# Layer 2's one-hot matrices: built on GpSimd by compares, where they had come back from DRAM as bytes

## The chip, the cores and the metric

The kernel runs on one core of one Trainium2 chip. The metric is the device time of one execution in microseconds; the median of three runs of the kernel before is 1989.32 us.

## The reference, cut to what matters

Two layers of a graph network over 100,000 nodes of 96 features and 50,000 edges that are sorted by destination, then a residual sum and a layer norm over each node:

```python
def _egnn_conv(x, src, dst, edge_attr, W_msg, W_edge, W_root, b):
    msg = x[src] @ W_msg + edge_attr @ W_edge
    agg = jax.ops.segment_max(msg, dst, num_segments=x.shape[0])
    agg = jnp.where(jnp.isneginf(agg), 0.0, agg)
    return agg + x @ W_root + b
c1 = jax.nn.leaky_relu(_egnn_conv(X, src, dst, edge_attr, W1_msg, W1_edge, W1_root, b1))
c2 = jax.nn.leaky_relu(_egnn_conv(c1, src, dst, edge_attr, W2_msg, W2_edge, W2_root, b2))
x = _layernorm(x + c2, axis=-1)
```

## The kernel before

It is written by hand for five engines, each with its own program, tied together by semaphores. Each layer has two stages.

**The edge phase.** For each of 98 groups of 512 edges, GpSimd gathers the source rows by indirect DMA (L359), TensorE transposes and multiplies them, VectorE runs a segmented maximum scan, and the result of each of 391 chunks of 128 edges is held in SBUF (the tile hold). Beside this, node tiles are multiplied by the root weights and stored to the DRAM tensor root.

**The merge.** The maxima have to be added to their nodes' rows. The core makes a list of T = 1172 steps; a step is one matmul (L535, two records each in the trace) of a one-hot matrix of 128x128 with a held chunk, added into a PSUM slot of one block of 128 nodes. Steps go in 147 batches of 8 (BATCH), the last with 4. The one-hot matrix of step t says which edge of the chunk ends at which node of the block: element (p, n) is 1 where the place `rel[p, t]` equals n. The tile rel holds one column of places for each step, the tile count the row 0 to 127 on all partitions, both in bf16. The tile onehot has two buffers (NS = 2) of 8 matrices in f32, so that batch k may be made when TensorE is done with batch k - 2 (semaphore stepped).

ScalarE seeds the PSUM slots from root (L641) and evacuates them (L655); a batch is let go only when its slots are seeded (semaphore seeded, with a count read from the tile open_words). In layer 1 the evacuated rows are stored as the nodes of layer 2. In layer 2 VectorE and ScalarE finish each of the 49 superblocks of 2048 nodes (function finish): leaky ReLU (L917), residual sum (L920), statistics in 16 pieces (L922), small steps (L930 to L936), and the scaling, 3 of 16 pieces on VectorE (L940) and 13 on ScalarE (L696). SyncE then stores the superblock. Three output buffers and two buffers of x let the stages run apart by that much.

**Where the one-hot matrices come from.** In layer 1 VectorE makes each batch with one compare of two broadcast inputs (one_hots, L902). GpSimd turns that batch into bytes (L375) and stores two batches with one DMA to the DRAM tensor onehot_bytes (L379). In layer 2 GpSimd loads the bytes of a batch (L391, a ring of four in the tile keep, which is free by then) and casts them to f32 into onehot (L404, semaphore grown), for which TensorE waits. VectorE's layer 1 compare also waits until GpSimd has read the buffer (semaphore shrunk), and SyncE waits for the byte stores before it lets layer 2's gathers go (semaphore ready).

The diff touches the program of GpSimd, the merge on TensorE, one_hots on VectorE, and one wait on SyncE.

Of the kernel before, what the change touches and what calls it, by code (L numbers as in the profile page):

```python
# [8 lines left out]
U8 = mybir.dt.uint8  # L9
ALU = mybir.AluOpType  # L10
ACT = mybir.ActivationFunctionType

P = 128
# [3 lines left out]
DMA = 16  # L17
# [7 lines left out]
BATCH = 8  # L25
RING = 8
NS = 2
UB = 8
EDGE_RING = 4
# [9 lines left out]
def gnn(nc, x, src, dst, edge_attr, weights, out):  # L39
# [17 lines left out]
    T = CH + NB - 1  # L57
    NBATCH = -(-T // BATCH)
# [7 lines left out]
    with ExitStack() as ctx:  # L66
# [3 lines left out]
        def sem(name):  # L70
            return ctx.enter_context(nc.semaphore(name))

        def sems(name, n=2):
            return [sem(f"{name}{i}") for i in range(n)]
# [3 lines left out]
        nodes_1 = nc.dram_tensor("nodes_1", (NSB * SBN, D), F32, kind="Internal").ap()  # L78
        keep_dram = nc.dram_tensor("keep_row", (E,), BF16, kind="Internal").ap()

        onehot_dram = nc.dram_tensor("onehot_bytes", (-(-NBATCH // 2), P, 2 * BATCH * P), U8, kind="Internal").ap()

        def table(a, s):
            return a[s * SBN:(s + 1) * SBN, :].rearrange("(p j) d -> p (j d)", j=RI)

# [6 lines left out]
        onehot = sb("onehot", [P, NS, BATCH, P], F32)  # L92
        keep = sb("keep", [P, EDGE_RING, GE], BF16)
# [6 lines left out]
        rel = sb("rel", [P, T], BF16)  # L100
# [18 lines left out]
        nodes_out = [arena[:, UNIT_RING * UW + i * SW:UNIT_RING * UW + (i + 1) * SW] for i in range(3)]  # L119
        x_in = [arena[:, UNIT_RING * UW + (3 + i) * SW:UNIT_RING * UW + (4 + i) * SW] for i in range(2)]  # L120
        assert HG == UG and BATCH == 2 * C and NODE_RING == 2 * NS and EDGE_RING == 4
        BW = BATCH * P
        bytes_out = x_in[0][:, 0:BW].bitcast(U8).rearrange("p (i n) -> p i n", i=2)
        bytes_back = keep[:].rearrange("p i n -> p (i n)").bitcast(U8).rearrange("p (i n) -> p i n", n=BW)


        flat = hold_all[:]
# [22 lines left out]
        ones = scratch(1)  # L150
        chunk_row = scratch(TP)
        place_row, place_i, chunk_i = scratch(TP), scratch(TP, I32), scratch(TP, I32)
        NPAIR = -(-NBATCH // 2)
        end_row, open_row, open_i = scratch(2 * NSB), scratch(NBATCH), scratch(NBATCH, I32)
        src_a, src_b = scratch(NE * C, I32), scratch(NE * C, I32)

# [13 lines left out]
            "ones_set", "turned", "scaled", "et_done", "em_full", "scanned", "eb_full", "held"))  # L170
        block_in, nt_full, nt_scaled, nt_done = sems("block_in", UNIT_RING), sem("nt_full"), sem("nt_scaled"), sem("nt_done")
        no_full, root_read, root_stored = sem("no_full"), sem("root_read"), sems("root_stored", UNIT_RING)
        primed, made, shrunk, grown, opened = (sem(n) for n in ("primed", "made", "shrunk", "grown", "opened"))
        bytes_stored, bytes_in = sems("bytes_stored"), sems("bytes_in", EDGE_RING)
        stepped, seeded, evacuated = sems("stepped"), sems("seeded"), sems("evacuated")
        root_back, nodes_stored = sems("root_back", UNIT_RING), sems("nodes_stored", 3)
        x_back, vec_2, var_done, dev_done, norm_set = sems("x_back"), sem("vec_2"), sem("var_done"), sem("dev_done"), sem("norm_set")
# [46 lines left out]
        def _(sp):  # L224
# [96 lines left out]
                    load_root(0, h + 8)  # L321
            for k in range(3):
                sp.wait_ge(nodes_stored[k], 2 * DMA * ((NSB + 2 - k) // 3))
            for i in range(2):
                sp.wait_ge(bytes_stored[i], DMA * ((NPAIR + 1 - i) // 2))
            sp.sem_inc(ready, 1)
            edge_phase(1)
            load_roots(1, 0)
# [16 lines left out]
        @block.gpsimd  # L345
        def _(pool):
            nc.gpsimd.memset(ident[:], 0.0).then_inc(counted, 1)
            pool.wait_ge(counted, 1)
            nc.gpsimd.affine_select(out=ident[:], in_=ident[:], compare_op=ALU.not_equal, fill=1.0, base=0,
                                    pattern=[[-1, P]], channel_multiplier=1).then_inc(ident_done, 1)  # L350
            nc.gpsimd.iota(steps_i, pattern=[[1, TP]], base=0, channel_multiplier=0).then_inc(counted, 1)
            nc.gpsimd.iota(number, pattern=[[P, KT]], base=0, channel_multiplier=1).then_inc(counted, 1)

            def gather(t):
                if t.o >= EDGE_RING:
                    pool.wait_ge(turned, max(t.o - EDGE_RING + 1, t.layer * NE))
                table_in, rows = (x, src_all) if t.layer == 0 else (nodes_1, src_perm)
                for i in range(C):
                    nc.gpsimd.indirect_dma_start(  # L359
                        out=gathered[t.ring][0:t.p, i, 0:D], out_offset=None, in_=table_in,  # L360
                        in_offset=bass.IndirectOffsetOnAxis(ap=rows[0:t.p, t.g * C + i:t.g * C + i + 1], axis=0),
                    ).then_inc(rows_in[t.ring], DMA)

            pool.wait_ge(src_in, DMA)
            for g in range(NE):
                if g == 8:
                    pool.wait_ge(rest_in, 2 * DMA)
                gather(EdgeGroup(0, g))
            for k in range(NBATCH):
                q, half = divmod(k, 2)  # L370
                if half == 0 and q >= 2:
                    pool.wait_ge(bytes_stored[q % 2], DMA * (q // 2))
                pool.wait_ge(made, k + 1)
                at = slice(half * BATCH * P, (half + 1) * BATCH * P)
                nc.gpsimd.tensor_copy(bytes_out[:, q % 2, at], onehot[:, k % NS, :, :].rearrange("p t n -> p (t n)")).then_inc(shrunk, 1)  # L375
                if half or k == NBATCH - 1:
                    pool.wait_ge(shrunk, k + 1)
                    upto = slice(0, at.stop)
                    nc.gpsimd.dma_start(onehot_dram[q][:, upto], bytes_out[:, q % 2, upto]).then_inc(bytes_stored[q % 2], DMA)  # L379
            for i in range(2):  # L380
                pool.wait_ge(bytes_stored[i], DMA * ((NPAIR + 1 - i) // 2))
            pool.wait_ge(ready, 1)
            pool.wait_ge(perm_made, 1)
            for g in range(NE):
                gather(EdgeGroup(1, g))

            def load_bytes(k):
                at = slice(k % 2 * BW, (k % 2 + 1) * BW)
                if k >= EDGE_RING:
                    pool.wait_ge(grown, k - EDGE_RING + 1)  # L390
                nc.gpsimd.dma_start(bytes_back[:, k % EDGE_RING, :], onehot_dram[k // 2][:, at]).then_inc(bytes_in[k % EDGE_RING], DMA)  # L391

            pool.wait_ge(scanned, 2 * NE)
            pool.wait_ge(no_full, 2 * NG)
            for k in range(EDGE_RING):
                load_bytes(k)
            for k in range(NBATCH):
                if k % 2 == 0:
                    pool.wait_ge(seeded[1], pool.value_load(open_words[0:1, min(k + 1, NBATCH - 1):min(k + 2, NBATCH)], min_val=1, max_val=NG))
                    pool.sem_inc(opened, 1)  # L400
                pool.wait_ge(bytes_in[k % EDGE_RING], DMA * (k // EDGE_RING + 1))
                if k >= NS:
                    pool.wait_ge(stepped[1], BATCH * (k - NS + 1))
                nc.gpsimd.tensor_copy(onehot[:, k % NS, :, :].rearrange("p t n -> p (t n)"), bytes_back[:, k % EDGE_RING, :]).then_inc(grown, 1)  # L404
                if k + EDGE_RING < NBATCH:
                    load_bytes(k + EDGE_RING)

        @block.tensor
        def _(pe):
# [110 lines left out]
            def merge(layer):  # L520
                pe.wait_ge(held, (layer + 1) * NE)
                pe.wait_ge(root_read, (layer + 1) * NG)
                for b in range(RING):
                    last = nc.tensor.matmul(bank[b], ident[:], flat[:, 0:512], start=True, stop=True)  # L524
                last.then_inc(primed, 1)
                for k in range(NBATCH):
                    n = min(BATCH, T - k * BATCH)
                    words = load_words(k * BATCH)
                    if layer == 0:
                        pe.wait_ge(made, k + 1)  # L530
                    else:
                        pe.wait_ge(grown, k + 1)
                    for i in range(n):
                        chunk_at, place_at = within(words[i] % WORD, (CH - 1) * D), within(words[i] >> 16, (RING * C - 1) * P)
                        nc.tensor.matmul(ps[:, bass.ds(place_at, P)], onehot[:, k % NS, i, :], flat[:, bass.ds(chunk_at, P)],  # L535
                                         start=False, stop=True, skip_group_check=True).then_inc(stepped[layer], 1)
# [169 lines left out]
        def _(dve):  # L706
# [188 lines left out]
            def one_hots():  # L895
                for k in range(NBATCH):
                    dve.wait_ge(seeded[0], dve.value_load(open_words[0:1, k:k + 1], min_val=1, max_val=NG))
                    if k >= NS:
                        dve.wait_ge(stepped[0], BATCH * (k - NS + 1))
                        dve.wait_ge(shrunk, k - NS + 1)  # L900
                    n = min(BATCH, T - k * BATCH)
                    nc.vector.tensor_tensor(  # L902
                        onehot[:, k % NS, 0:n, :], count[:].rearrange("p (a n) -> p a n", a=1).broadcast_to([P, n, P]),
                        rel[:, k * BATCH:k * BATCH + n].rearrange("p (t a) -> p t a", a=1).broadcast_to([P, n, P]),
                        ALU.is_equal).then_inc(made, 1)
# [38 lines left out]
            edge_phase(0)  # L944
            one_hots()
            dve.wait_ge(stepped[0], T)
            dve.wait_ge(shrunk, NBATCH)
            for i in range(NODE_RING):
                last = nc.vector.memset(nodes_t[i][D:D + 1, :], 1.0)
            last.then_inc(ones_set, 1)  # L950
# [27 lines left out]
```

## Time and profile before

| | |
|---|---|
| median of three runs | 1989.32 us (1987.37 to 1993.87) |
| the profiled execution | 1989.72 us, span 1987.9 us |
| mean granted TensorE clock | 0.944 |
| layer 1 merge, first to last matmul of L535 | about 553 to 935 us of the span |
| layer 2 merge, first to last byte cast | 1451.4 to 1958.3 us |
| end of the span after it | 29.6 us |

The profile is of one execution. An engine's row gives its busy time; idle time before a group of instructions is put down to what ended it. POOL is GpSimd, DVE VectorE, ACT ScalarE, PE TensorE's matmuls, PEld its weight loads and SP SyncE. Times in the timeline are microseconds from the span's start.

### The profile page before, as it was taken

How to read it: one execution, taken by the hardware profiler on the slowest of the kernel's cores; microseconds unless marked ns; L12 is line 12 of the kernel's file. 1: busy time of each engine (PE TensorE's matmuls, PEld its weight loads, DVE VectorE, ACT ScalarE, POOL GpSimd, SP SyncE). 2: the span in 40 equal slices, each digit the busy share in tenths (PEclk: the TensorE clock that was granted, in tenths of full speed). 3: DMA queues.
4: the chain of work that ended last, by engine and by line, in shares of the span. 5: the costliest groups of instructions: out<-in, count | busy, mean ns of one | idle time of the engine just before them, and what ended most of it. 6: DMA issues, size and time to landing. Idle time of an engine off the chain costs nothing.

```text
span 1987.9 us, 37900 instructions
## 1 busy us (share of the span) xinstructions
PE 1639.4 (82%) x11634; PEld 1371.9 (69%) x11634; DVE 1317.9 (66%) x2436; ACT 1085.8 (55%) x2452; POOL 1215.6 (61%) x1307
## 2 busy tenths in 40 slices
PE   4899999999988877786899999999987766566563
PEld 2378888888867776675677777777777656556553
DVE  4375555555544444443677777777729999999997
ACT  1144444444423444453566666666627777878776
POOL 7777777777345554454777777777567545444442
PEclk8699999999999999999999999999999888888886
DMA  5368888878657788886677777777669889888885
GB/s 70 77 167 228 222 233 223 232 223 234 186 180 226 249 266 269 272 286 235 165 210 215 209 213 212 213 211 211 175 217 271 266 261 268 259 267 265 266 260 145
DMA packets 544344, 440.17 MB, mean 221 GB/s; under 512 B 445604, under 2 KB 446955, under 8 KB 544155
## 3 DMA queue, kind: packets, MB, share of 16 engines
q1 hardware_dynamic: 476380, 282.87, 50.3%
q0 software_dynamic: 38032, 77.00, 14.9%
q10 hardware_dynamic: 29742, 77.88, 10.4%
q8 instruction: 106, 1.74, 0.4%
q14 instruction: 84, 0.68, 0.1%
HBM read 264.25 MB, written 173.37 MB: 220 GB/s over the span
## 4 chain that ended last, share of the span: by engine, by line
PE 41%; DVE 23%; POOL 20%; issue 12%; ACT 1%; DMA 1%; SPq 1%; DVEq 0%; ACTq 0%; POOLq 0%
POOL arena L359 20%; PE ps L535 17%; PE ps L456 9%; DVE stats L922 6%; DVE arena L920 5%; PE ps L447 5%; DVE arena L917 4%; PE ps L427 4%; PE ps L416 2%; DVE arena L940 2%; PE ps L421 2%; PE ps L435 2%; DVE small L933 1%; DMA arena<-nodes,src_perm 1%; DVE small L930 1%
## 5 line engine op out<-in xcount | busy, mean ns | idle before, releaser
L535 PE MATMUL ps<-hold,onehot 128*128 x4688 | 643.2, 295 | 247.8 <-POOL onehot L404 151.2
L535 PEld LDWEIGHTS ps<-hold,onehot 128*128 128x128 f32 x4688 | 593.0, 205 | 299.3 <-issue 299.1
L359 POOL DMA_INDIRECT arena<-in_x_dram,src_all x392 | 379.1, 967 | 136.8 <-issue 115.7
L456 PEld LDWEIGHTS ps<-w_root,onehot 97*128 97x128 f32 x3136 | 395.1, 192 | 91.7 <-issue 91.3
L359 POOL DMA_INDIRECT arena<-nodes,src_perm x392 | 370.0, 944 | 124.6 <-issue 123.4
L456 PE MATMUL ps<-w_root,onehot 97*128 97x128 f32 x3136 | 413.6, 275 | 0.6 <-ACT onehot L593 0.6
L842 DVE TENSOR_TENSOR_SCAN arena<-keep,arena,ps 96x512 f32<-96x512 bf16 x196 | 248.4, 1267 | 169.1 <-PE ps L427 168.5
L902 DVE TENSOR_TENSOR onehot<-count,rel 128x1024 f32<-128x1024 bf16 x147 | 181.8, 1237 | 204.2 <-PE ps L535 174.4
L404 POOL CAST onehot<-keep 128x1024 f32<-128x1024 uint8 x147 | 192.1, 1307 | 197.7 <-ACT ps L641 149.2
L655 ACT COPY arena<-ps 128x384 f32<-128x384 f32 x392 | 166.4, 476 | 247.8 <-PE ps L535 247.8
L375 POOL CAST arena<-onehot 128x1024 uint8<-128x1024 f32 x147 | 153.9, 1047 | 196.5 <-DVE onehot L902 196.5
L447 PE MATMUL ps<-ident,arena 128*96 128x128 f32 x1568 | 243.5, 277 | 0.0
L696 ACT ACTIVATE arena<-arena,small 128x96 f32<-128x96 f32 x637 | 233.3, 453 | 2.5 <-DVE small L936 2.5
L593 ACT COPY onehot<-ps 96x512 f32<-96x512 f32 x196 | 114.9, 586 | 179.1 <-PE ps L447 179.0
L427 PE MATMUL ps<-arena,w_edge 128*96 128x512 f32 x392 | 208.4, 614 | 2.7 <-DVE arena L842 1.6
L447 PEld LDWEIGHTS ps<-ident,arena 128*96 128x96 f32 x1568 | 162.0, 126 | 42.2 <-issue 42.2
L641 ACT COPY ps<-arena 128x384 f32<-128x384 f32 x392 | 175.4, 487 | 17.9 <-PE ps L524 17.9
L416 PE MATMUL ps<-ident,arena 128*128 128x128 f32 (+1 forms) x784 | 125.5, 284 | 66.3 <-DMA arena<-nodes,src_perm 31.1
L603 ACT COPY arena<-ps 128x384 f32<-128x384 f32 x196 | 93.8, 479 | 127.7 <-PE ps L456 126.8
L832 DVE TENSOR_TENSOR onehot<-ps,onehot 96x512 f32<-96x512 f32 x196 | 134.6, 687 | 33.0 <-ACT onehot L595 27.8
L416 PEld LDWEIGHTS ps<-ident,arena 128*128 128x128 f32 (+1 forms) x784 | 92.5, 146 | 77.2 <-issue 36.7
L860 DVE COPY arena<-ps 128x384 f32<-128x384 f32 x196 | 106.6, 544 | 50.6 <-PE ps L456 50.2
(104 smaller groups left out, 1570.2 us busy)
## 6 DMA issues: line engine op xcount, KB each, us to landing
root<-arena ACTq DMA_DIRECT2D x196, 384.0 KB
arena<-root SPq DMA_DIRECT2D x196, 384.0 KB, 4.4
nodes<-arena SPq DMA_DIRECT2D x98, 384.0 KB, 3.0
arena<-nodes SPq DMA_DIRECT2D x98, 384.0 KB
arena<-in_x_dram SPq DMA_DIRECT2D x97, 384.0 KB
arena<-in_x_dram SPq DMA_DIRECT2D x48, 768.0 KB, 6.9
out_dram<-arena SPq DMA_DIRECT2D x48, 768.0 KB, 4.6
keep<-onehot_bytes POOLq DMA_DIRECT2D x147, 128.0 KB, 4.3
```

Source lines behind the costliest of these rows:

```text
L359: nc.gpsimd.indirect_dma_start(out=gathered[t.ring][0:t.p, i, 0:D], out_offset=None, in_=table_in, in_offset=bass.IndirectOffsetOnAxis(ap= ...
L404: nc.gpsimd.tensor_copy(onehot[:, k % NS, :, :].rearrange("p t n -> p (t n)"), bytes_back[:, k % EDGE_RING, :]).then_inc(grown, 1)
L416: last = nc.tensor.transpose(et_ps[:, r:t.cols:C], gathered[t.ring][0:t.p, r, :], ident[0:t.p, 0:t.p])
L427: nc.tensor.matmul(em_ps[0:D, 0:t.cols], w_edge[:, t.layer, :], edges_t[t.b2][:, 0:t.cols], start=True, stop=True).then_inc(em_full, 1)
L447: last = nc.tensor.transpose(nt_ps[m % 2][0:D, i * P:(i + 1) * P], node_in[u % UNIT_RING][:, at:at + D], ident[:])
L456: last = nc.tensor.matmul(no_ps[m % 2][:, i * P:(i + 1) * P], nodes_t[m % NODE_RING][0:D + 1, i * P:(i + 1) * P], w_root[0:D + 1, layer * ...
L535: nc.tensor.matmul(ps[:, bass.ds(place_at, P)], onehot[:, k % NS, i, :], flat[:, bass.ds(chunk_at, P)], start=False, stop=True, skip_group ...
L641: nc.scalar.copy(slot[:, n % RING, :, 0:D], root_in[u % UNIT_RING][:, at:at + C * D].rearrange("p (j d) -> p j d", d=D),).then_inc(seeded[ ...
L655: nc.scalar.copy(nodes_out[s % 3][:, at:at + C * D].rearrange("p (j d) -> p j d", d=D), slot[:, n % RING, :, 0:D],).then_inc(evacuated[lay ...
L696: last = nc.scalar.activation(nodes_out[s % 3][:, at], nodes_out[s % 3][:, at], ACT.Identity, bias=small[:, 5 + 2 * (s % 2), j:j + 1], sca ...
L842: nc.vector.tensor_tensor_scan(msgs[t.b2][0:D, at], keep[0:D, t.b2, at], em_ps[0:D, at], msgs[1 - t.b2][0:D, GE - 1:GE], ALU.min, ALU.max) ...
L902: nc.vector.tensor_tensor(onehot[:, k % NS, 0:n, :], count[:].rearrange("p (a n) -> p a n", a=1).broadcast_to([P, n, P]), rel[:, k * BATCH ...
```

## The change

The bytes go: the DRAM tensor, GpSimd's 147 casts to bytes and 74 stores in layer 1, its 147 loads and 147 casts from bytes in layer 2, and the waits that belonged to them. In layer 2, for each step, GpSimd compares the counting row (128x128, bf16) with that step's column of rel, one value for each partition, and writes one f32 matrix of 128x128; the last compare of a batch lifts the semaphore made_2, for which TensorE waits. That is 1172 compares. The waits for seeded and stepped stay as they were.

```diff
-            for k in range(NBATCH):
-                q, half = divmod(k, 2)
-                if half == 0 and q >= 2:
-                    pool.wait_ge(bytes_stored[q % 2], DMA * (q // 2))
-                pool.wait_ge(made, k + 1)
-                at = slice(half * BATCH * P, (half + 1) * BATCH * P)
-                nc.gpsimd.tensor_copy(bytes_out[:, q % 2, at], onehot[:, k % NS, :, :].rearrange("p t n -> p (t n)")).then_inc(shrunk, 1)
-                if half or k == NBATCH - 1:
-                    pool.wait_ge(shrunk, k + 1)
-                    upto = slice(0, at.stop)
-                    nc.gpsimd.dma_start(onehot_dram[q][:, upto], bytes_out[:, q % 2, upto]).then_inc(bytes_stored[q % 2], DMA)
-            for i in range(2):
-                pool.wait_ge(bytes_stored[i], DMA * ((NPAIR + 1 - i) // 2))
...
-            for k in range(EDGE_RING):
-                load_bytes(k)
             for k in range(NBATCH):
                 if k % 2 == 0:
                     pool.wait_ge(seeded[1], pool.value_load(open_words[0:1, min(k + 1, NBATCH - 1):min(k + 2, NBATCH)], min_val=1, max_val=NG))
                     pool.sem_inc(opened, 1)
-                pool.wait_ge(bytes_in[k % EDGE_RING], DMA * (k // EDGE_RING + 1))
                 if k >= NS:
                     pool.wait_ge(stepped[1], BATCH * (k - NS + 1))
-                nc.gpsimd.tensor_copy(onehot[:, k % NS, :, :].rearrange("p t n -> p (t n)"), bytes_back[:, k % EDGE_RING, :]).then_inc(grown, 1)
-                if k + EDGE_RING < NBATCH:
-                    load_bytes(k + EDGE_RING)
+                for i in range(min(BATCH, T - k * BATCH)):
+                    t = k * BATCH + i
+                    last = nc.gpsimd.tensor_scalar(onehot[:, k % NS, i, :], count[:], rel[:, t:t + 1], None, ALU.is_equal)
+                last.then_inc(made_2, 1)
...
-                        pe.wait_ge(grown, k + 1)
+                        pe.wait_ge(made_2, k + 1)
...
-                        dve.wait_ge(shrunk, k - NS + 1)
...
-            dve.wait_ge(shrunk, NBATCH)
...
-            for i in range(2):
-                sp.wait_ge(bytes_stored[i], DMA * ((NPAIR + 1 - i) // 2))
             sp.sem_inc(ready, 1)
```

## Rows read from the trace of the kernel before

**Rows 1.** The page: span, and busy time of each engine over it.
```profile
span 1987.9 us, 37900 instructions
PE 1639.4 (82%) x11634; PEld 1371.9 (69%) x11634; DVE 1317.9 (66%) x2436; ACT 1085.8 (55%) x2452; POOL 1215.6 (61%) x1307
```

**Rows 2.** Windows of layer 2's merge: stretch, length, busy time, clock, DMA share, GB/s.
```profile
1452.00:1475.00 23.00, 19.83 (x156) 18.17 (x157) 0.00 (x0) 4.58 (x13) 16.34 (x22) 1.00 0.60 192
1475.00:1950.00 475.00, 314.95 (x2150) 294.15 (x2149) 442.37 (x1234) 369.46 (x1000) 246.87 (x266) 0.86 0.87 260
1962.00:1988.00 26.00, 0.00 (x0) 0.00 (x0) 16.48 (x57) 16.09 (x45) 0.00 (x0) 0.55 0.34 92
```

**Rows 3.** Waits of POOL from 1450 to 1960 us: total, times, longest.
```profile
POOL onehot L404 <- ACT ps L641: 149.2, 33, 7.4
POOL onehot L404 <- PE ps L535: 47.1, 43, 2.9
POOL keep L391 <- POOL onehot L404: 41.0, 136, 0.5
```

**Rows 4.** Timeline around 1604 us: DVE and POOL in one round.
```profile
1603.28 1.66 DVE L940 TENSOR_SCALAR arena<-arena,small 128x96 f32<-128x96 f32 x3
1603.36 1.04 POOL L404 CAST onehot<-keep 128x1024 f32<-128x1024 uint8 x1 [5.18 <-ACT ps L641]
...
1604.86 1.75 DVE L917 SCALAR_TENSOR_TENSOR arena<-arena 128x1536 f32<-128x1536 f32 x1
1605.22 2.28 POOL L404 CAST onehot<-keep 128x1024 f32<-128x1024 uint8 x1
1606.64 2.47 DVE L920 TENSOR_TENSOR arena<-arena 128x1536 f32<-128x1536 f32 x1
```

**Rows 5.** Timeline of the last two rounds, with POOL idle.
```profile
1962.44 1.75 DVE L917 SCALAR_TENSOR_TENSOR arena<-arena 128x1536 f32<-128x1536 f32 x1
...
1971.04 1.75 DVE L917 SCALAR_TENSOR_TENSOR arena<-arena 128x1536 f32<-128x1536 f32 x1
```

**Rows 6.** Single lines: duration min/median/max in ns, first and last start.
```profile
L917 DVE SCALAR_TENSOR_TENSOR arena<-arena x49: 1743/1749/3054, 1475.1 to 1971.0; 128x1536 f32<-128x1536 f32 x49
...
L920 DVE TENSOR_TENSOR arena<-arena x49: 1757/2472/3082, 1476.8 to 1972.8; 128x1536 f32<-128x1536 f32 x49
...
L940 DVE TENSOR_SCALAR arena<-arena,small x147: 316/324/1178, 1488.9 to 1979.4; 128x96 f32<-128x96 f32 x147
...
L930 DVE TENSOR_TENSOR small<-stats x49: 184/376/1254, 1482.0 to 1977.3; 128x16 f32<-128x16 f32 x49
...
L933 DVE SCALAR_TENSOR_TENSOR small<-small x49: 174/175/1512, 1482.6 to 1977.9; 128x16 f32<-128x16 f32 x49
...
L404 POOL CAST onehot<-keep x147: 1036/1048/2790, 1451.4 to 1955.7; 128x1024 f32<-128x1024 uint8 x147
```

**Rows 7.** POOL's groups over the span: busy us, mean ns, idle before.
```profile
L404 POOL CAST onehot<-keep 128x1024 f32<-128x1024 uint8 x147 | 192.1, 1307 | 197.7 <-ACT ps L641 149.2 <-PE ps L535 47.1 <-issue 1.2
...
L391 POOL DMA_DIRECT2D keep<-onehot_bytes x147 | 78.9, 537 | 61.5 <-POOL onehot L404 41.0 <-PE ps L456 14.9 <-PE ps L535 2.8
...
L349 POOL TENSOR_SCALAR_AFFINE_SELECT ident<-ident 128x128 f32<-128x128 f32 x1 | 0.3, 283 | 0.2 <-POOL ident L347 0.2
L347 POOL MEMSET ident<- 128x128 f32 x1 | 0.2, 204 | 0.3 <-POOLq L967 0.3
...
L967 POOL MEMSET const-float32-0.0<- 128x1 f32 x1 | 0.1, 98 | 0.2 <-issue 0.2
```

**Rows 8.** Layer 1's merge: PE's waits (545 to 935), the byte stores' queue (555 to 930).
```profile
PE ps L535 <- issue: 73.0, 142, 1.3
...
q0 software_dynamic: 5760, 18.88, 13.6%
```

**Rows 9.** Timeline between the layers: the last byte store, layer 2's first load.
```profile
933.20 0.54 POOL L379 DMA_DIRECT2D onehot_bytes<-arena  x1 [0.30 <-POOL arena L375]
...
938.35 0.59 SPq L259 DMA_DIRECT2D arena<-in_edge_attr_dram  x1
```

More of the change, by code:

```diff
@@ L79, in gnn @@
         keep_dram = nc.dram_tensor("keep_row", (E,), BF16, kind="Internal").ap()
-        onehot_dram = nc.dram_tensor("onehot_bytes", (-(-NBATCH // 2), P, 2 * BATCH * P), U8, kind="Internal").ap()
         def table(a, s):
@@ L121, in gnn @@
         assert HG == UG and BATCH == 2 * C and NODE_RING == 2 * NS and EDGE_RING == 4
-        BW = BATCH * P
-        bytes_out = x_in[0][:, 0:BW].bitcast(U8).rearrange("p (i n) -> p i n", i=2)
-        bytes_back = keep[:].rearrange("p i n -> p (i n)").bitcast(U8).rearrange("p (i n) -> p i n", n=BW)
         flat = hold_all[:]
@@ L152, in gnn @@
         place_row, place_i, chunk_i = scratch(TP), scratch(TP, I32), scratch(TP, I32)
-        NPAIR = -(-NBATCH // 2)
         end_row, open_row, open_i = scratch(2 * NSB), scratch(NBATCH), scratch(NBATCH, I32)
@@ L172, in gnn @@
         no_full, root_read, root_stored = sem("no_full"), sem("root_read"), sems("root_stored", UNIT_RING)
-        primed, made, shrunk, grown, opened = (sem(n) for n in ("primed", "made", "shrunk", "grown", "opened"))
-        bytes_stored, bytes_in = sems("bytes_stored"), sems("bytes_in", EDGE_RING)
+        primed, made, made_2, opened = (sem(n) for n in ("primed", "made", "made_2", "opened"))
         stepped, seeded, evacuated = sems("stepped"), sems("seeded"), sems("evacuated")
@@ L385, in _ @@
                 gather(EdgeGroup(1, g))
[L387 to L391, printed above, removed]
             pool.wait_ge(scanned, 2 * NE)
             pool.wait_ge(no_full, 2 * NG)
-            for k in range(EDGE_RING):
-                load_bytes(k)
             for k in range(NBATCH):
```

## Prediction

> **What bounds the kernel now.** I read the page first, then windows by stage, then the waits of the one stage that the change rebuilds, then its timeline, where single instructions can be seen to hold each other up. The page alone misleads: over the whole span TensorE is the busiest engine [rows 1]. In the windows of layer 2's merge the order is another: from 1475 to 1950 us VectorE is busy 442.37 of 475 us, TensorE 314.95, ScalarE 369.46, GpSimd 246.87, and the DMA engines stand at 0.87 [rows 2]. So VectorE sets the pace there, and the reader should look at what its busy time is made of.
>
> A round (one superblock) takes VectorE (1971.0 - 1475.1) / 48 = 10.33 us on average [rows 6]. With GpSimd idle, at the very end, the same round takes 1971.04 - 1962.44 = 8.60 us [rows 5]. The difference, 1.73 us a round or 83 us over 48 rounds, is mostly VectorE waiting inside its own instructions: L917 takes 1749 ns or 3054, L920 1757 or 2472 and more, one L940 324 or 1178, L930 184 to 1254, L933 174 to 1512 [rows 6]. The timeline shows with whom: a cast of GpSimd that starts at 1605.22, inside L917, lasts 2.28 us in place of 1.04, and L920, which follows L917, lasts 2.47 in place of 1.76; the L940 that meets the cast of 1603.36 is late by about as much as the cast lasts [rows 4, 6]. So a GpSimd instruction that reads SBUF and VectorE's L917, L920, L940 and small two-input steps exclude each other here; one waits until the other is through.
>
> GpSimd has slack in that stage. Its loop lasts from 1451.4 to 1955.67 + 2.62 = 1958.3 us, 507 us (2.62 is the length of the last cast, in the timeline) or 3.45 us a batch, and of this it waits 149.2 us for seeds, which are late because VectorE is late, and 47.1 us for TensorE [rows 3]. Casts take 192.1 us of it, of which 147 x 1.04 = 153 would be needed alone, and load issues 78.9 us [rows 6, 7].
>
> **The change part by part.**
>
> *Removed from layer 1.* GpSimd's casts and stores there hold nobody up in any large amount; TensorE's idle time in that merge is 73.0 us of its own issue, the time between the last matmul of a batch and the first of the next, when it reads the next eight step words [rows 8]. I take it that this read is slowed by DMA traffic, which no row proves. The byte stores are 13.6% of the 16 DMA engines' time there [rows 8]. If the 73.0 us falls in that proportion, 10 us are gained; bounds are 0 (the read doesn't care) and 20 (twice the proportion). I take 10.
>
> *Removed between the layers.* The last byte store is issued at 933.20 and layer 2's first load leaves at 938.35 [rows 9]. A store of nodes is under way in those 5 us as well, so I cost the removed wait at nothing. If the bytes had been what was late, at most a few us would be gained.
>
> *Removed from layer 2.* 147 casts, 153 us without their stalls, and 147 load issues, 78.9 us, and 41.0 us in which a load waited for its cast [rows 3, 6, 7]. None of the three is on the path that sets the end while GpSimd has 196 us of slack, so their removal alone is worth only what they take from VectorE: at most the 83 us above.
>
> *Added to layer 2.* 1172 compares on GpSimd. No such row is in the trace. From below: an eighth of the shortest cast, 1036 / 8 = 130 ns, which has nothing fixed per instruction. A 128x128 memset, which reads nothing, takes 204 ns. An affine select of 128x128 f32, which reads one tensor, compares and writes f32, takes 283 ns [rows 6, 7]. From above, the far row is 537 ns for a load issue [rows 7]. The affine select is nearest in size and kind. It lacks the fetch of one place for each partition: something between nothing and the 98 ns of the smallest GpSimd instruction [rows 7]. Instructions in a queue may overlap a little on the other hand. I take 300 ns from one compare to the next, with 220 to 400 as a range that I keep. 1172 x 0.30 = 352 us.
>
> The Trainium skill (GPSIMD Engine Reference, § 7, Performance pitfalls for Q7 kernels) speaks against many short instructions with a small read each: it puts some 102 cycles on a read command that does not pipeline with the one before it. At the 1.2 GHz of its § 1 this is an estimate of 0.085 us for each column of places, and if all of it came on top of the affine select, 0.368 us a compare and 1172 x 0.068 = 80 us more than my sum. No run here shows it.
>
> *Stalls of GpSimd.* GpSimd will now run nearly without pause, so it meets all of VectorE's excluding instructions: 1.75 + 1.76 us for L917 and L920 in each of 49 rounds, and about 1.4 us in three L940 and four small steps [rows 6]. The short ones partly hide in a compare's own start. I take 3.8 us a round, 186 us; without any hiding it is 49 x 4.9 = 241 us.
>
> *Start of a batch.* The waits for seeded and stepped stay; I put 0.1 us on each of 147, 15 us.
>
> So GpSimd's loop needs 352 + 186 + 15 = 553 us where it has 507 now: +46 us. It becomes the bound of the stage. Queued behind its wait are only its own compares; TensorE waits for made_2, ScalarE's evacuations for TensorE, VectorE's rounds for those. TensorE's eight steps (16 records) need 19.83 x 16 / 156 = 2.03 us at the full clock [rows 2], and with the gap between batches stay below the 553 / 147 = 3.76 us that GpSimd then takes.
>
> *The end.* After the last cast there are now 29.6 us, with two VectorE rounds of 8.60 us, one of them backlog [rows 5]. If GpSimd is late, some of this backlog is gone: 0 to 8.6 us, and I take 4.
>
> **Sum**, against the profiled execution's 1989.7 us (its span is 1987.9, and it stands 0.4 us above the median): 1989.7 + 46 - 10 - 4 = 2022 us.
>
> The break-even is close. With 1172 compares, 10 ns on each is 12 us, and the sum comes back to 1989.7 us at 1172 x d = 352 - 32, d = 273 ns.
>
> **The rivals.**
>
> *VectorE stays the bound and gets faster* (the other side). If compares are short, VectorE waits for one compare at most where it now waits for a whole cast of 1.04 us. A round has nine excluding instructions; if half of them wait 0.2 us, it takes 8.60 + 0.9 = 9.5 us, and 48 x (10.33 - 9.5) = 40 us are gained, with layer 1's 10 us 1940 us. This needs GpSimd to keep up: 23.9 compares a round, 3.8 us of stalls and 0.3 us, so d = (9.5 - 4.1) / 23.9 = 226 ns, and the gain begins below 273 ns. For it speaks that a cast streams an element in about 1 ns (1036 ns for 1024) and a memset of the right size takes 204 ns [rows 6, 7]; against it, that the select of the right size takes 283 ns.
>
> *Dearer compares.* If the place of each partition costs as much as a whole smallest instruction, d is 283 + 98 = 381 ns, and 1172 x 0.081 = 95 us come on top: 2117 us. For it speaks that no cheap row with a separate column operand exists on GpSimd; against it, that the fetch may be hidden.
>
> *No change.* Near d = 273 ns the shorter stalls of VectorE and the longer work of GpSimd cancel, and the result is 1984 to 1996 us.
>
> **How the numbers follow.** 0.3% of the time, 6 us, is about what a measurement of this kernel can tell from no change. The forecast (GpSimd the bound, d from 275 to 340 ns) has 0.40, dearer compares 0.24, VectorE faster 0.28, no change 0.08. So faster 0.28, same 0.08, slower 0.64. The likeliest case's own range is 1996 to 2077 us; its upper end is the sum with 241 us of stalls (2022 + 55). Over all cases the range is 1940 us (VectorE's gain in full) to 2140 (d = 400 ns: 2022 + 1172 x 0.10 = 2139).
>
> **What would show it.** The compare's spacing on GpSimd in layer 2's first 20 us, before VectorE begins, is d itself. Right: 0.28 to 0.34 us, GpSimd busy to over 0.9 of the stage, no wait of it for ScalarE's seeds, VectorE idle between rounds for evacuations, and L917 and L920 near 1.75 us more often. Layer 1's merge should be some 10 us shorter and its issue gaps smaller. Wrong: VectorE without pause at 9.5 us a round, or compares of 0.2 or of 0.4 us. A further danger is TensorE's granted clock, 0.86 in the stage now and 0.55 after TensorE has stopped [rows 2]: 0.55 is near the lower of its levels, 1.2 of 2.4 GHz. With longer pauses it could fall, and eight steps at half the clock, about 4.1 us, would be longer than GpSimd's 3.76 us.

## The result, and the profile after

The changed kernel takes 2261.87 us in the median of 8 runs (2260.48 to 2264.72), the kernel before 1990.24 us (8 runs). The ratio is 1.1365, 95% interval 1.1353 to 1.1378. The forecast was 2022 us with a range of 1940 to 2140. The sign was right; the size was not, and the time lies outside the range.

Lines have moved: the compare is L375, TensorE's step L505 (before L535), VectorE's L917, L920 and L940 are L886, L889 and L909, ScalarE's seeds are L611.

The page of the changed kernel, its span, the engines' busy time, TensorE's granted clock in 40 slices, and the chain that ended last (against [rows 1]):

```profile
span 2261.7 us, 38337 instructions
PE 1761.4 (78%) x11634; PEld 1481.5 (66%) x11634; DVE 1245.5 (55%) x2436; ACT 1087.6 (48%) x2452; POOL 1563.9 (69%) x1964
PEclk9799999999999999899999999876666676776666
POOL 46%; PE 39%; issue 9%; DMA 2%; DVE 1%; POOLq 1%; SPq 1%; ACT 0%; DVEq 0%; ACTq 0%
```

The same chain in the kernel before:

```profile
PE 41%; DVE 23%; POOL 20%; issue 12%; ACT 1%; DMA 1%; SPq 1%; DVEq 0%; ACTq 0%; POOLq 0%
```

VectorE has all but left the chain, and GpSimd has nearly half of it (33% are the compares, 13% the gathers of the edge phase). Windows of the changed kernel: the first 25 us of layer 2's merge, and the long part of it (columns as in [rows 2]):

```profile
1425.00:1450.00 25.00, 13.40 (x68) 10.82 (x67) 0.00 (x0) 3.36 (x8) 21.38 (x38) 0.82 0.44 150
1475.00:2200.00 725.00, 415.34 (x2074) 383.64 (x2075) 365.59 (x1210) 362.99 (x977) 725.00 (x1036) 0.70 0.51 145
```

GpSimd, the fifth pair of numbers, is busy in all 725 of 725 us. VectorE, the third, is busy half the time, where it was 442.37 of 475 us before [rows 2]. The compare's line by itself (duration min/median/max in ns, first and last start), GpSimd's waits in that stage, TensorE's in it, and VectorE's:

```profile
L375 POOL TENSOR_SCALAR onehot<-count,rel x1172: 590/596/2223, 1428.6 to 2240.5; 128x128 f32<-128x128 bf16 x196
```

```profile
POOL onehot L375 <- ACT ps L611: 23.2, 1, 23.2
...
PE ps L505 <- POOL onehot L375: 347.6, 146, 5.6
...
DVE small L904 <- ACT small L660: 364.4, 47, 16.8
```

The 149.2 and 47.1 us for which GpSimd waited on seeds and on TensorE before [rows 3] are gone; its only wait is the 23.2 us ahead of the first compare. TensorE waits for nearly every batch. VectorE's long waits are put down to ScalarE's L660, and ScalarE's own program stands behind an evacuation (L625) that waits for TensorE, over the whole span 621.8 us where it was 247.8 before:

```profile
L625 ACT COPY arena<-ps 128x384 f32<-128x384 f32 x392 | 168.2, 481 | 621.8 <-PE ps L505 621.8
```

The timeline of GpSimd in the stage's first stretch, before VectorE's first round begins at 1476.8 us, one merged row, shows 36 compares in 20.78 us, or 577 ns each, without a pause:

```profile
1454.61 20.78 POOL L375 TENSOR_SCALAR onehot<-count,rel 128x128 f32<-128x128 bf16 x36
```

VectorE's lines after, which answer to [rows 6]:

```profile
L886 DVE SCALAR_TENSOR_TENSOR arena<-arena x49: 1742/1745/1771, 1476.8 to 2244.8; 128x1536 f32<-128x1536 f32 x49
...
L889 DVE TENSOR_TENSOR arena<-arena x49: 1757/1808/1811, 1478.5 to 2246.6; 128x1536 f32<-128x1536 f32 x49
...
L909 DVE TENSOR_SCALAR arena<-arena,small x147: 316/345/647, 1501.2 to 2253.2; 128x96 f32<-128x96 f32 x147
```

A round now takes (2244.8 - 1476.8) / 48 = 16.0 us. But VectorE no longer waits inside its instructions: L917's 3054 ns at the most are 1771 now, L920's 2472 at the median are 1808. Added up over the instructions of finish, the time above each line's shortest was 87 us before and is 18 us after (the expectations below say 85).

Layer 1 gained. TensorE's waits in layer 1's merge, against [rows 8]:

```profile
PE ps L505 <- issue: 57.9, 146, 1.1
...
PE ps L505 <- DVE onehot L871: 2.0, 1, 2.0
```

The issue gaps are 57.9 us, where they were 73.0. TensorE's waits for VectorE's compare fell too; before they were

```profile
PE ps L535 <- DVE onehot L902: 7.5, 5, 2.0
```

The matmuls of that merge end some 22 us earlier, and the first compare of layer 2 starts at 1428.6 us where the first cast started at 1451.4 [rows 6].

The account against the two profiled executions: GpSimd's loop, from its first to the end of its last instruction, went from 507 to 2240.5 + 0.6 - 1428.6 = 812 us, +305; its start moved by -23; what follows it went from 29.6 to 20.6 us, -9. That is +273, and the spans differ by 2261.7 - 1987.9 = 273.8 us.

### The profile page after: what moved, and what is told of

Its sections match the earlier page's. It is cut to its first block, busy times and chain, and to the rows that moved or that the text cites. A ratio compares the mean times of both kernels' runs of the same rounds, so it can differ in the third digit from the quotient of the medians.

```text
span 2261.7 us, 38337 instructions
## 1 busy us (share of the span) xinstructions
PE 1761.4 (78%) x11634; PEld 1481.5 (66%) x11634; DVE 1245.5 (55%) x2436; ACT 1087.6 (48%) x2452; POOL 1563.9 (69%) x1964
## 4 chain that ended last, share of the span: by engine, by line
POOL 46%; PE 39%; issue 9%; DMA 2%; DVE 1%; POOLq 1%; SPq 1%; ACT 0%; DVEq 0%; ACTq 0%
POOL onehot L375 33%; PE ps L505 13%; POOL arena L350 13%; PE ps L426 9%; PE ps L417 5%; PE ps L397 4%; PE ps L386 2%; DMA arena<-nodes,src_perm 2%; PE ps L391 2%; PE ps L405 2%; PE ps L494 1%; POOLq L369 1%; SPq L224 0%; PE ps L441 0%; PE ps L444 0%
## 5 line engine op out<-in xcount | busy, mean ns | idle before, releaser
L505 PE MATMUL ps<-hold,onehot 128*128 x4688 | 764.0, 330 | 410.5 <-POOL onehot L375 350.6
L505 PEld LDWEIGHTS ps<-hold,onehot 128*128 128x128 f32 x4688 | 700.7, 237 | 475.1 <-issue 475.1
L375 POOL TENSOR_SCALAR onehot<-count,rel 128x128 f32<-128x128 bf16 x1172 | 812.5, 712 | 23.2 <-ACT ps L611 23.2
L625 ACT COPY arena<-ps 128x384 f32<-128x384 f32 x392 | 168.2, 481 | 621.8 <-PE ps L505 621.8
L904 DVE RECIPROCAL small<-small 128x16 f32<-128x16 f32 x49 | 12.4, 253 | 365.5 <-ACT small L660 365.5
L611 ACT COPY ps<-arena 128x384 f32<-128x384 f32 x392 | 176.8, 495 | 17.9 <-PE ps L494 17.9
```

Of the source, the lines that this page charges most:

```text
L375: last = nc.gpsimd.tensor_scalar(onehot[:, k % NS, i, :], count[:], rel[:, t:t + 1], None, ALU.is_equal)
L611: nc.scalar.copy(slot[:, n % RING, :, 0:D], root_in[u % UNIT_RING][:, at:at + C * D].rearrange("p (j d) -> p j d", d=D),).then_inc(seeded[ ...
L625: nc.scalar.copy(nodes_out[s % 3][:, at:at + C * D].rearrange("p (j d) -> p j d", d=D), slot[:, n % RING, :, 0:D],).then_inc(evacuated[lay ...
```

## The experiments

Times are medians beside the kernel before on the same chip; ratios are to it.

**What a compare costs.** The prediction's main unknown, priced by itself: ten batches of the changed kernel use ten forms, before VectorE's work begins.

```diff
+                if k == 5:
+                    last = nc.gpsimd.tensor_scalar(here, wide, rel[:, 40:41], None, ALU.is_equal)
+                elif k == 7:
+                    last = nc.gpsimd.tensor_tensor(here, wide, <8 columns of rel, broadcast>, ALU.subtract)
+                elif k == 8:
+                    last = nc.gpsimd.tensor_scalar(here, wide, 5.0, None, ALU.is_equal)
...
+                        if k == 1:
+                            last = nc.gpsimd.tensor_scalar(to, count[:], 5.0, None, ALU.is_equal)
+                        elif k == 2:
+                            last = nc.gpsimd.tensor_scalar(to, count[:], slopes[:, 0:1], None, ALU.is_equal)
+                        elif k == 3:
+                            last = nc.gpsimd.tensor_scalar(to[:, 0:64], count[:, 0:64], col, None, ALU.is_equal)
+                        elif k == 4:
+                            last = nc.gpsimd.tensor_scalar(to, ident[:], slopes[:, 0:1], None, ALU.is_equal)
+                        elif k == 6:
+                            last = nc.gpsimd.tensor_scalar(to, count[:], col, None, ALU.add)
+                        elif k == 9:
+                            last = nc.gpsimd.tensor_copy(to, count[:])
```

> The changed kernel, but the first ten batches of layer 2 use other forms on GpSimd (their one-hot matrices are wrong or partly left out): batch 0 and all from 10 on the compare as it is; 1 a compare with an immediate; 2 an f32 column; 3 only 64 of 128 columns; 4 an f32 row and an f32 column; 5 one compare of 1024 elements with one column; 6 an add in place of the compare; 7 one subtraction of two broadcast tensors, 1024 elements; 8 one compare of 1024 with an immediate; 9 eight plain casts of 128. Theory A: the 577 ns of a compare are mostly fixed, for the instruction and its column. Then half the width still costs over 480 ns, the immediate about 300 ns, and one compare of 1024 elements about 1.4 us. Theory B: they are mostly per element, some 3 ns each. Then half the width costs about 380 ns, the immediate still over 500 ns, and 1024 elements 3.3 us or more. Theory C: the cost is in the conversion of bf16; then the f32 row and column of batch 4 cost about 300 ns.

The whole took 2257.82 us (one run). GpSimd's timeline, one row for each form:

```profile
1426.01 4.68 POOL L398 TENSOR_SCALAR onehot<-count,rel 128x128 f32<-128x128 bf16 x8 [22.20 <-ACT ps L634]
1430.78 4.66 POOL L386 TENSOR_SCALAR onehot<-count 128x128 f32<-128x128 bf16 x8
1435.54 4.67 POOL L388 TENSOR_SCALAR onehot<-count,slopes 128x128 f32<-128x128 bf16 x8
1440.17 3.33 POOL L390 TENSOR_SCALAR onehot<-count,rel 128x64 f32<-128x64 bf16 x8
1443.46 4.67 POOL L392 TENSOR_SCALAR onehot<-ident,slopes 128x128 f32<-128x128 f32 x8
1448.10 2.86 POOL L376 TENSOR_SCALAR onehot<-count,rel 128x1024 f32<-128x1024 bf16 x1
1452.23 4.69 POOL L394 TENSOR_SCALAR onehot<-count,rel 128x128 f32<-128x128 bf16 x8 [1.28 <-PE ps L528]
1456.88 1.90 POOL L378 TENSOR_TENSOR onehot<-count,rel 128x1024 f32<-128x1024 bf16 x1
1459.29 2.77 POOL L380 TENSOR_SCALAR onehot<-count 128x1024 f32<-128x1024 bf16 x1 [0.51 <-PE ps L528]
1462.12 1.97 POOL L396 CAST onehot<-count 128x128 f32<-128x128 bf16 x8
```

Eight compares with a column, an immediate, an f32 column, an f32 row or an add in place of the compare all take 4.66 to 4.69 us: the column, the types and the operation make no difference that matters. Start to start within a batch (a stretch less one instruction, over seven) they stand at 0.58 to 0.59 us, the half width at (3.33 - 0.45) / 7 = 0.41, the cast at (1.97 - 0.30) / 7 = 0.24. From 128 to 1024 elements a compare grows by (2.86 - 0.60) / 896 = 2.5 ns an element, so of its 0.58 us some 0.32 are elements and 0.26 are fixed. Theories A and C fall; B's slope was a little high, and its fixed part too low. The layer's own cast runs at about 1 ns an element (1036 ns for 1024, [rows 6]), the subtraction of two tensors at 1.9, this form at 2.5. Why this form streams so slowly no run here shows.

The prediction named, outside its sum, a price for the fetch of the column, taken from what the Trainium skill (GPSIMD Engine Reference, § 7, Performance pitfalls for Q7 kernels) gives for a small read command, such as one for each gather index. This trace doesn't show such a price: the immediate, which has no column, is not cheaper. The same page's § 4.1, Engine selection, counts operations with one input as running roughly at line rate. At the 1.2 GHz of its § 1 the cast agrees, at about one cycle an element; this one-input compare doesn't, at 2.5 ns or about three cycles, and the measurement decides.

**Is it the price of the compare, or the string of 1172 instructions?** The same instructions in the same places, with a cheap one of the same size. The matrices are not one-hot.

```diff
-                    last = nc.gpsimd.tensor_scalar(onehot[:, k % NS, i, :], count[:], rel[:, t:t + 1], None, ALU.is_equal)
+                    last = nc.gpsimd.tensor_copy(onehot[:, k % NS, i, :], count[:])
```

> The changed kernel with each compare replaced by a cast of the counting row into the same matrix (the matrices are not one-hot): 1172 instructions of the same size in the same places, with 0.238 us from one to the next in place of 0.578. If the price of a compare is what the prediction missed and the rest of its sum stands, GpSimd needs 279 + 141 + 15 = 435 us, less than VectorE's rounds, and the kernel is faster than before: 1910 to 1945 us. If the string of short instructions itself, with its waits for VectorE, keeps the stage long, it is slower than before: over 2000 us.

1961.68 us, ratio 0.9862 (0.9824 to 0.9899): 300 us less than the changed kernel, and less than the kernel before. It is slower than the 1910 to 1945 us expected, since GpSimd now waits again. Its line and its waits:

```profile
L375 POOL CAST onehot<-count x1172: 288/295/1910, 1430.2 to 1929.8; 128x128 f32<-128x128 bf16 x196
its engine sat idle before it (us, times) until:
  PE ps L505: 72.4, 74
  ACT ps L611: 34.5, 9
```

So the change's structure would have gained 1.4% with an instruction of 0.24 us. The price is what made it slow. Most of that gain is layer 1's: of the 32 us between the two profiled spans 21 are an earlier start of the stage, 7 a shorter loop of GpSimd and 4 a shorter end.

**Between the two.** All compares over 64 of the 128 columns (the right halves are not made).

```diff
+                    last = nc.gpsimd.tensor_scalar(onehot[:, k % NS, i, 0:64], count[:, 0:64], rel[:, t:t + 1], None, ALU.is_equal)
```

> The changed kernel with every compare over the first 64 of the 128 columns alone (the right halves of the matrices are not made). The same 1172 instructions at 412 ns in place of 578. If the stage's time is the number of compares times their spacing plus a fixed sum of waits, it takes 2262 - 1172 x 0.166 = 2067 us. If half as long compares also meet VectorE less, it is up to 30 us below that.

2110.9 us, ratio 1.0602 (1.0584 to 1.0619): 151 us less than the full width, not 195. GpSimd waited for TensorE again, 29.1 us, and the time of its compares above their shortest, which is mostly waiting for VectorE, came to 158 us where the full width has 143. Spacing and time: 0.58 us 2262, 0.41 us 2111, 0.24 us 1962. About 0.9 us of the kernel for each nanosecond, less than the 1.17 that the number of compares alone would give, since waits come back as the compares get shorter.

**Half of the compares** (every second matrix is not made):

```diff
-                for i in range(min(BATCH, T - k * BATCH)):
+                for i in range(0, min(BATCH, T - k * BATCH), 2):
```

> The changed kernel with a compare for every second step alone (the other matrices are not made). If the string of compares is the path that sets the end, 586 of them go at 577 ns, 338 us, and part of the 136 us in which compares wait for VectorE: 1924 us or less, unless VectorE's rounds bound it first. If VectorE becomes the bound, a round shows 8.6 us and what short compares take from it; with 9.5 us it ends near 1428.6 + 25 + 49 x 9.5 + 17 = 1936 us. If compares were slow only because of what TensorE or VectorE do at the same time, the time falls by much less than 300 us.

1970.25 us, ratio 0.9882 (0.9859 to 0.9906): 292 us less, with 586 x 0.577 = 338 us of compares gone. The expected 1924 us was missed by 46; GpSimd's wait for TensorE in the stage, 0 in the changed kernel, is about as much (the row below), and its compares' time above their shortest hardly fell (131 us, 143 in the changed kernel).

```profile
POOL onehot L375 <- PE ps L505: 49.4, 40, 2.6
```

**Layer 1's share.** The changed kernel with layer 1's byte casts, stores and waits put back:

```diff
+            for k in range(NBATCH):
+                q, half = divmod(k, 2)
...
+                nc.gpsimd.tensor_copy(bytes_out[:, q % 2, at], onehot[:, k % NS, :, :].rearrange("p t n -> p (t n)")).then_inc(shrunk, 1)
...
+                    nc.gpsimd.dma_start(onehot_dram[q][:, upto], bytes_out[:, q % 2, upto]).then_inc(bytes_stored[q % 2], DMA)
```

> The changed kernel with layer 1's part undone: GpSimd still casts layer 1's matrices to bytes and stores them, with all waits of the kernel before; layer 2 makes its own by compares and reads no bytes. If the 20.6 us by which layer 1's merge got shorter come from the bytes' traffic and waits, this takes 2262 + 21 = 2283 us, and the gaps between TensorE's batches in layer 1 go back from 58 to about 78 us. If layer 1 got shorter for another reason (order of instructions, another placing in memory), it stays at 2262 us.

2291.35 us, ratio 1.1508 (1.1485 to 1.1531), 29 us above the changed kernel. TensorE's waits in layer 1's merge are back:

```profile
PE ps L527 <- issue: 74.3, 142, 1.3
PE ps L527 <- DVE onehot L894: 7.9, 5, 2.0
```

So the removal did pay in layer 1, by some 22 us of that merge and up to 29 us of the whole. That the issue gaps shrink because the step words are read faster beside less DMA traffic was not taken apart from the other things that go with the bytes.

**VectorE's waits, in the kernel before.** The changed kernel showed short instructions to be kind to VectorE. Three ways to use that, all with the bytes kept. First, cut each cast in 4 pieces, and in 8:

```diff
-                nc.gpsimd.tensor_copy(onehot[:, k % NS, :, :].rearrange("p t n -> p (t n)"), bytes_back[:, k % EDGE_RING, :]).then_inc(grown, 1)
+                w = BW // 4
+                for j in range(4):
+                    last = nc.gpsimd.tensor_copy(onehot[:, k % NS, :, :].rearrange("p t n -> p (t n)")[:, j * w:(j + 1) * w], bytes_back[:, k % EDGE_RING, j * w:(j + 1) * w])
+                last.then_inc(grown, 1)
```

> The kernel before, with each cast of 1024 elements cut into 4 of 256. If VectorE waits for one GpSimd instruction at a time, as long as that reads, its waits shrink from 0.7 to 1.3 us to about 0.25, the 85 us to some 25, and GpSimd still has room (147 x 4 x 0.33 = 194 us in place of 153): about 1935 us. If queued casts hold the shared path through the whole batch, VectorE's waits stay and the casts only take longer: 1990 to 2010 us.

> The same with 8 pieces of 128, the shape of the changed kernel's compares, 0.238 us each as measured: 1.9 us a batch in place of 4.62. This takes the changed kernel's form (eight short instructions a batch) with a cheap instruction. If the number of instructions was what cost the changed kernel its time, this is slow as well, over 2050 us. If it was the length of a compare, this is as fast as with 4 pieces, about 1930 to 1945 us.

With 4 pieces 1976.95 us, ratio 0.9934 (0.9911 to 0.9958), with 8 pieces 2052.97 us, ratio 1.0325 (1.0312 to 1.0339). VectorE's waiting fell from 87 to 38 and 26 us, about as expected. But the 1935 us and the 1930 to 1945 us that were expected with it were missed, since GpSimd's waiting grew. Its casts of 256 elements, which need about 0.4 us, in the stage:

```profile
L406 POOL CAST onehot<-keep 128x256 f32<-128x256 uint8 x588 | 322.9, 595 | 57.7 <-PE ps L538 36.8 <-ACT ps L644 19.0 <-issue 1.8
```

Time above the shortest was 40 us for whole casts, 120 for 4 pieces, 145 for 8. The wait doesn't vanish; most of it moves from VectorE to GpSimd, and with 8 pieces GpSimd is the busier of the two (387 of 450 us, from 1480 to 1930, and VectorE 317). That experiment was expected to be fast if a compare's length was the cause, and it was not: with the loads of bytes beside them, eight short instructions a batch already cost 63 us. Without the loads (the casts in place of compares, above) GpSimd's loop took 500 us, beside 507 in the kernel before. So the string of instructions isn't free, but what it was seen to cost is 63 us, beside the 300 of the compares' price.

Second, every fifth batch by compares, the others by bytes:

```diff
+            own = lambda k: k % 5 == 4
...
+                if own(k):
+                    pool.wait_ge(stepped[1], BATCH * (k - NS + 1))
+                    for i in range(min(BATCH, T - k * BATCH)):
+                        t = k * BATCH + i
+                        last = nc.gpsimd.tensor_scalar(onehot[:, k % NS, i, :], count[:], rel[:, t:t + 1], None, ALU.is_equal)
+                    last.then_inc(grown, 1)
+                    continue
```

> The kernel before, with every fifth batch of layer 2 made by compares and the others from bytes (layer 1 stores all bytes). GpSimd's load per round goes to about 8.4 + 8.2 / 5 = 10.1 us and VectorE's waits fall by a fifth: if both hold, 1975 us. If a compared batch of 4.6 us or more leaves TensorE and VectorE without work, since only two batches are buffered, it is 2000 us or more.

2020.22 us, ratio 1.015 (1.0135 to 1.0165): the worse of the two cases that were expected. TensorE stands at 29 batches for up to 7.1 us:

```profile
PE ps L547 <- POOL onehot L409: 155.6, 29, 7.1
```

An average over batches was the wrong sum: one batch that takes two or three times the others still holds TensorE up with two buffers. More buffers were not tried.

Third, load the bytes of two batches with one DMA, 74 issues in place of 147; then the same with casts in 2 and in 4 pieces:

```diff
-            def load_bytes(k):
...
+            def load_bytes(q):
+                upto = min(2 * BW, (NBATCH - 2 * q) * BW)
+                if q >= 2:
+                    pool.wait_ge(grown, 2 * (q - 2) + 2)
+                to = bytes_back[:, q % 2 * 2:q % 2 * 2 + 2, :].rearrange("p i n -> p (i n)")
+                nc.gpsimd.dma_start(to[:, 0:upto], onehot_dram[q][:, 0:upto]).then_inc(bytes_in[q % 2], DMA)
...
+                if k % 2 and k // 2 + 2 < NPAIR:
+                    load_bytes(k // 2 + 2)
```

> The kernel before, with layer 2's bytes loaded two batches at a time: 74 load issues on GpSimd where there were 147. If a part of VectorE's 85 us of waiting comes from casts that stand behind a load issue (L917 and L933 late by 1.3 us, longer than a cast), about half of that part goes, some 15 us: 1975 us. If only the casts themselves matter, no change: 1990 us.

> The kernel before with loads in pairs and each cast cut into 2 of 512. Loads in pairs alone gave 1967 us and left VectorE 61 us of waiting, most of it one cast long; casts of half the length should halve that for 147 x 0.1 = 15 us more work on GpSimd, which has slack: 1945 to 1960 us. If GpSimd's own waits for VectorE grow as with 4 pieces (118 us), nothing is gained: 1967 us or more.

> The same with 4 pieces of 256. VectorE's waits should fall to about 30 us, GpSimd's rise to about 118: its loop then takes 147 x 4 x 0.34 + 118 + 40 + 40 = 400 us or a little more and is shorter than VectorE's 49 rounds: 1935 to 1955 us. If a batch that meets L917 and L920 comes so late that TensorE and the evacuations stand, as with 4 pieces and single loads, 1965 us.

Pairs alone: 1967.07 us, ratio 0.9884 (0.9869 to 0.9898), 23 us less where some 15 were expected. With 2 pieces: 1968.0 us, 0.9885 (0.987 to 0.99), which can't be told from pairs alone. With 4 pieces: 1957.65 us, 0.984 (0.9817 to 0.9863), the fastest kernel here that computes the reference. These gains are under 2%, but their intervals leave out 1. L917's late cases are gone with pairs alone, and with 4 pieces L920 is late at the median by 0.08 us in place of 0.72. The first of these rows is of the pairs alone:

```profile
L918 DVE SCALAR_TENSOR_TENSOR arena<-arena x49: 1743/1749/1759, 1475.4 to 1949.4; 128x1536 f32<-128x1536 f32 x49
```

```profile
L924 DVE TENSOR_TENSOR arena<-arena x49: 1757/1832/1836, 1479.2 to 1946.1; 128x1536 f32<-128x1536 f32 x49
```

## Why the prediction was wrong, point by point

*What bounds the kernel before:* right. VectorE's rounds set the pace, with 1.73 us of waiting in each, and GpSimd had slack. With half of GpSimd's load issues a round took (1949.4 - 1475.4) / 48 = 9.88 us in place of 10.33.

*GpSimd becomes the bound, TensorE and VectorE wait behind it:* right, in the signs that were named for it (GpSimd busy throughout, no wait for seeds after the first, VectorE idle between rounds, L917 and L920 near 1.75 us). The first sign named, a spacing of 0.28 to 0.34 us, did not come.

*1172 compares at 300 ns:* this is the step that failed. It was the largest term, 352 us; measured, 1172 x 0.577 = 676 us, 324 us more. The price came from the nearest row by shape, the affine select at 283 ns [rows 7], and its range was cut at 400 ns although the far row stood at 537. The compare lies above all of them. Of the rows that were used only the cast gives a rate, about 1 ns an element; the memset and the affine select are single rows of 128 elements, in which a fixed part and a part per element can't be told apart. That this form streams an element in 2.5 ns, no row of before could show. The rival of dearer compares had the sign of the error but looked for it in the column of places, 98 ns at the most; the form with an immediate shows that the column costs nothing.

*Stalls of GpSimd, 186 us:* measured 812 - 676 = 136 us. By the count of time above the shortest it is 143 us, of which some 135 lie on compares that overlap L917 or L920: 2.75 us a round, beside the 3.5 that those two last. So the short steps of VectorE hide in a compare, as was guessed, and a part of L917 and L920 too.

*Start of a batch, 15 us:* nothing, the row of 36 compares has no pause.

*Layer 1, -10 us:* the start of the stage moved by -23, and with the bytes put back 29 us were lost. The direction was right, the size twice what was taken and a little past its bound of 20. Some 15 us are the issue gaps that the prediction meant; 5.5 us are TensorE's waits for VectorE's compare (7.5 before, 2.0 after, 7.9 with the bytes put back), which it had put at nothing.

*The end, -4 us:* -9.

With the price alone put right the prediction's sum would be 2022 + 324 = 2346 us. The four smaller terms were off the other way, and with them it is 2346 - 50 - 15 - 13 - 5 = 2263 us. So the mechanism held and one price was off by a factor of 1.9; that the forecast missed by 240 us and not by 324 is the luck of the smaller terms.

*The break-even at 273 ns* holds up as far as it was tried: at 0.24 us the kernel is 1.4% faster than before, at 0.41 us 6% slower, and a straight line between the two crosses it at about 0.27 us (an estimate). Since the smaller terms were off, that agreement is in part luck. *VectorE faster, 1940 us at 226 ns* came close for another instruction, 1962 us at 240 ns, but not by its own sum: a round fell only to 10.07 us where 9.5 was forecast, and two thirds of the gain came from layer 1.

*TensorE's clock:* the granted clock of the stage fell from 0.86 to 0.70, between its two levels, while TensorE stood 347.6 us waiting for batches, and eight steps take 3.77 us in places, near the 4.1 us that the prediction gave for half the clock, as in this row of the changed kernel; a batch of compares takes 8 x 0.577 = 4.62 us, so it didn't bound:

```profile
1706.86 3.77 PE L505 MATMUL ps<-hold,onehot 128*128 x16 [0.88 <-POOL onehot L375]
```

## What to carry to other kernels

Where a change puts a thousand instructions of a form that the trace doesn't have on one engine, the nearest row by shape is not a bound: ask for a fixed part and a part per element, and keep as upper end what the slowest plausible rate gives. On GpSimd the form decides: for the same 128 elements a cast took 0.24 us and a compare or an add with a scalar 0.58. And when two engines exclude each other, cutting one's work in pieces moves the waiting to it; look for the one with slack, and take whole instructions away (one load for two batches) before cutting.

## What the runs showed of the hardware that was not expected

VectorE's two large instructions hardly wait for a compare that is under way. The compare takes 0.58 us, yet L920 is late by at most 1811 - 1757 = 54 ns and L917 by 29. L940, the scaling, is late by up to 647 - 316 = 331 ns. A cast of 1024 elements made L920 late by over 700 ns [rows 6]. The other way round the wait is whole: the longest compare lasted 2223 ns, some 1.6 us over its own length. The Trainium skill (SBUF — State Buffer, Who interferes with whom) has a VectorE instruction with two SBUF inputs contend with a GpSimd instruction that reads SBUF, over a shared port pair that it calls an exclusive lock. The casts and the waiting compares agree with that; L917's and L920's few tens of nanoseconds show that they are not kept out for the whole of a compare, and the measurement decides. It would fit that a GpSimd instruction excludes these two only while it reads, and that a compare has its 128 elements read long before it is done; no run here separates reading from computing.
